# Gated cross-attention and routed experts: the last batch's chain by halves of its tokens, and weight chunks split in another order with ten staging places

**Profiler page.** One profiled execution on the slowest core, in us unless ns is written; L12 is line 12 of the kernel. 1 busy time (PEld: TensorE's weight loads), 2 busy tenths in 40 slices (PEclk: granted clock), 3 DMA queues, 4 the chain that ended last, 5 costly groups with the idle time before them and its releaser, 6 DMA issues.

```text
span 450.2 us, 9872 instructions
## 1 busy us (share of the span) xinstructions
PE 370.9 (82%) x3287; PEld 201.5 (45%) x3288; DVE 295.6 (66%) x694; ACT 189.5 (42%) x322; POOL 134.5 (30%) x106
## 2 busy tenths in 40 slices
PE   2768898898978899679689830999999999999980
PEld 1234354455633566336344520345555544555540
DVE  5397787957899679956877999355444554455540
ACT  2000552363543536447777543144444444444430
POOL 1061070001218110330205536014443433434443
PEclk9985896999888999999788965799999999999997
DMA  5994599459317938110136936278977788778664
GB/s 172 241 270 130 156 379 353 116 143 391 127 41 243 261 78 274 40 65 0 48 91 194 403 121 178 52 133 147 145 138 135 134 130 147 129 132 140 117 105 47
DMA packets 103258, 71.41 MB, mean 159 GB/s; under 512 B 72159, under 2 KB 94495, under 8 KB 103199
## 3 DMA queue, kind: packets, MB, share of 16 engines
q1 hardware_dynamic: 88230, 57.90, 47.6%
q0 software_dynamic: 7728, 11.44, 13.8%
q10 hardware_dynamic: 7260, 1.55, 2.1%
HBM read 30.26 MB, written 13.42 MB: 97 GB/s over the span
## 4 chain that ended last, share of the span: by engine, by line
PE 52%; DVE 31%; DMA 7%; issue 3%; POOL 3%; SPq 2%; ACT 1%; POOLq 0%; ACTq 0%; DVEq 0%
PE PT L1340 12%; PE PS L1340 11%; DVE MX L932 6%; PE PY L1351 4%; PE PM L1351 3%; DVE MXW L996 3%; PE PK L1254 2%; PE PY L1161 2%; PE PS L1219 2%; PE PY L1275 2%; SPq L480 2%; PE PK L1259 2%; PE PY L1353 2%; PE PM L1353 2%; DMA QS<-MT 2%
## 5 line engine op out<-in xcount | busy, mean ns | idle before, releaser
L761 ACT ACTIVATE PR<-PK 128x384 f32<-128x384 f32 (+1 forms) x128 | 66.0, 542 | 78.9 <-PE PK L1259 78.5
L710 POOL DMA_INDIRECT out<-PR,XG x39 | 60.6, 1553 | 105.4 <-DMA out<-PR,XG 67.1
L932 DVE TENSOR_REDUCE MX<-PS 128x3 f32<-128x480 f32 (+1 forms) x84 | 47.9, 598 | 17.3 <-PE PS L1219 16.7
L1254 PE MATMUL PK<-CB 128*128 128x384 bf16 (+1 forms) x128 | 48.9, 382 | 4.9 <-DMA QS<-MT 2.7
L696 POOL DMA_INDIRECT xs<-XR,POS x32 | 35.4, 1107 | 47.6 <-DVE XR L1096 35.5
L1259 PE MATMUL PK<-QS,KS 99*128 99x192 bf16 (+1 forms) x256 | 48.9, 274 | 0.0
L814 ACT ACTIVATE VA<-VA 128x512 f16<-128x512 f32 x39 | 24.6, 630 | 56.8 <-DVE VA L1121 56.8
L1124 DVE TENSOR_TENSOR VA<-VA 128x512 f16<-128x512 f32 x39 | 27.0, 692 | 27.2 <-ACT VA L814 27.2
L1275 PE MATMUL PY<-PR,VA 128*32 128x192 f32 (+1 forms) x512 | 40.6, 385 | 0.9 <-ACT PR L761 0.9
L1121 DVE SCALAR_TENSOR_TENSOR VA<-PT,DOWN,VA 128x512 f32<-128x512 f32 x20 | 15.0, 751 | 28.7 <-PE PT L1340 28.7
L1259 PEld LDWEIGHTS PK<-QS,KS 99*128 99x128 bf16 x256 | 26.4, 103 | 14.6 <-issue 3.1
(11 more groups left out here) (208 smaller groups left out, 661.5 us busy)
## 6 DMA issues: line engine op xcount, KB each, us to landing
W1S<-w SPq DMA_DIRECT2D x27, 512.0 KB, 6.3
QS<-PART SPq DMA_DIRECT2D x42, 128.0 KB, 3.7
KS<-PART SPq DMA_DIRECT2D x36, 128.0 KB, 3.6
C<-w SPq DMA_DIRECT2D x8, 512.0 KB, 5.1
VA<-w SPq DMA_DIRECT2D x5, 512.0 KB, 8.8
X<-x SPq DMA_DIRECT2D x4, 512.0 KB, 9.2
W1S<-ctx_t SPq DMA_DIRECT2D x4, 512.0 KB, 5.9
C<-ctx_in SPq DMA_DIRECT2D x4, 512.0 KB, 7.5
```

Source lines behind the costliest of these rows:

```text
L710: pool.indirect_dma_start(out[:, :], bass.IndirectOffsetOnAxis(XG[:, j, 0:1].bitcast(U32), 0), YO[:, j % 4, :], None, compute_op=ALU.add). ...
L761: nc.scalar.activation(PR[:, n % P_BUFS, 2 * pair:2 * pair + 2, 0:w], PK[pair][:, 0:2 * w].rearrange("p (h q) -> p h q", h=2), ACT.Exp).th ...
L932: nc.vector.tensor_reduce(MX[:, b % 2, t, heads.start:heads.stop:DB], max_bank(i)[0][:, 0:nh * BAND].rearrange("p (h c) -> p h c", h=nh), ...
L1254: nc.tensor.matmul(bank_, ident_b, CB[:, C_MT + c0:C_MT + c0 + w].unsqueeze(1).to_broadcast([P, 2, w]), start=True, stop=False, skip_group ...
```

**Old kernel.**

| | us |
|---|---|
| time, median of 3 runs | 452.14 (451.44 to 453.75) |
| the profiled execution, own time | 452.34 |
| its span in the trace | 450.2 |

**Reference program.**

```python
def xattn(q, k, v, W_proj, b_proj):              # q = layernorm(x), k = v = ctx
    scores = jnp.einsum('bhqd,bhkd->bhqk', qh, kh) * scale
    scores = jnp.where(dist[None, None] > WINDOW, -jnp.inf, scores)
    attn = jax.nn.softmax(scores, axis=-1)
    y = jnp.einsum('bhqk,bhkd->bhqd', attn, vh)
    return y.transpose(0, 2, 1, 3).reshape(Bsz, Tlen, N_EMBD) @ W_proj.T + b_proj

def ffn(x, Wg, W1, W2, W3):
    scores = jnp.einsum('btd,ed->bte', x, Wg)
    topk_scores, topk_idx = jax.lax.top_k(scores, K)
    topk_probs = jax.nn.softmax(topk_scores, axis=-1)
    h = jax.nn.silu(jnp.einsum('btd,eid->btei', x, W1)) * jnp.einsum('btd,eid->btei', x, W2)
    expert_out = jnp.einsum('btei,edi->bted', h, W3)
    gating = jnp.sum(one_hot(topk_idx, E) * topk_probs[..., None], axis=-2)
    return jnp.einsum('bte,bted->btd', gating, expert_out)

x = x + tanh(g_xattn) * xattn(layernorm(x), ctx, ctx, W_proj, b_proj)
x = x + tanh(g_ffn) * ffn(layernorm(x), Wg, W1, W2, W3)
```

**Modification.**

- The last batch's second layernorm, normalised rows, transposes, gate, top two, rank and gates go in two halves of its tokens; its first sends stand ahead of the second half's top two.
- ScalarE copies the last batch's transposes out of PSUM (all but the first), and writes the high half of both rows of a token in one instruction; VectorE writes both low halves, and GpSimd's copy of the low half is left out for that batch.
- The chunks of the first weight matrix alternate with those of the other two. Chunks of the latter are staged in ten places: six loaded ahead (four at unit 8 of batch 2), four behind the last attention unit. One more high half is made inside the attention (14 for 13); seven more and two low halves stand in the chain, where there were eight and six; the rest stand behind the table.
- For batch 2, normalised rows to gate are spread over more units, and the rank follows the top two by a unit. The exponential of the score difference (`ediff`) stands a step behind the top two.
- The rows that fill up an expert's region go from HBM to HBM. The last batch's `out` rows are stored from SyncE's queue, in halves. TensorE's warming matmuls behind the second projection are 8 for 26. TensorE waits for the last four low halves only ahead of the fourth hidden tile.

```diff
--- before.py
+++ after.py
@@ -59,21 +59,20 @@
-STAGES = (0, 1, 2, 0, 1, 2, 0, 1, 3, 4, 5, 6, 2, 0, 1, 3)
+X_SCALE = 2.0 ** 11
+SPLIT_ORDER = [chunk for i in range(E) for chunk in ((0, i), (1 + i // (E // 2), i % (E // 2)))]
+SPLIT_ORDER += [(w, e) for w in (1, 2) for e in range(E // 2, E)]
+STAGED = [i for i, (w, _) in enumerate(SPLIT_ORDER) if w]
+PLACES = 6
...
-    n = i - E
-    before = [m for m in range(n) if STAGES[m] == STAGES[n]]
-    return STAGES[n], len(before) + 1, before[-1] + E if before else (E - 1 if STAGES[n] == 2 else None)
-X_SCALE = 2.0 ** 11
-SPLIT_ORDER = ([(0, e) for e in range(E)] + [(w, e) for w in (1, 2) for e in range(E // 2)] +
-               [(w, e) for w in (1, 2) for e in range(E // 2, E)])
+    n = STAGED.index(i)
+    return (n, 1) if n < PLACES else (n - PLACES, 2) if n < E else (n - 2, 1) if n < E + 4 else (n - E - 2, 2)
@@ -223,9 +222,11 @@
                 steps += {0: [("wturn",)], 1: [("wcast",)]}.get(v, [])
-                if 2 <= v < 4 * NG - 1:
+                if v >= 2:
                     steps.append(("whigh", splits))
                     splits += 1
+            if b == B - 2 and v == 8:
+                steps.append(("wstage",))
             if b + 2 < B:
...
@@ -233,18 +234,23 @@
     b = B - 1
-    highs, lows = iter(range(splits, NCHUNKS)), iter(range(splits, NCHUNKS))
-    last = ["high", ("yturn", b, NG - 1), "high", ("ynorm", b, NG - 1), ("pturn", b, 0), ("pturn", b, 1), "high", "low", "low",
-            ("proj", b, 0), "high", "low", ("proj", b, 1), ("ln2", b), "high", "low", ("xn2", b), "high", "low", ("gturn", b, 0),
-            ("gturn", b, 1), "high", ("gate", b, 0), ("gate", b, 1), ("top2", b, 0), ("gates", b, 0), ("rank", b, 0),
-            "high", "low", ("scores2", b), ("top2", b, 1), ("gates", b, 1), ("rank", b, 1), ("send", b, 0),
-            ("send", b, 1), ("table",)]
+    highs, lows = iter(range(splits, NCHUNKS)), iter(range(splits - 1, NCHUNKS))
+    last = ["high", "low", ("yturn", b, NG - 1), ("ynorm", b, NG - 1), ("pturn", b, 0), ("pturn", b, 1), "high", "high", "high",
+            "low", ("proj", b, 0), ("ln2", b, 0), ("proj", b, 1), ("xn2", b, 0), ("ln2", b, 1), ("gturn", b, 0), ("xn2", b, 1),
+            "high", ("gate", b, 0), ("gturn", b, 1), ("top2", b, 0), ("ediff", b, 0), ("rank", b, 0), ("gates", b, 0),
+            ("gate", b, 1), ("send", b, 0), "high", "high", ("scores2", b), ("top2", b, 1), ("ediff", b, 1), ("rank", b, 1),
+            ("gates", b, 1), ("send", b, 1), ("table",)]
     for step in last:
...
+def by_scalar(step):
+    return step[1] < B - 2 or step[1] == B - 1 and step[:3] != ("pturn", B - 1, 0)
 def routed(b, part):
...
@@ -255,12 +261,13 @@
     steps = [[], [("yturn", b, NG - 1), ("ynorm", b, NG - 1)], [("pturn", b, 0), ("pturn", b, 1)],
-             [("proj", b, 0), ("proj", b, 1)], [("ln2", b)], [("xn2", b)], [("gturn", b, 0), ("gturn", b, 1)],
-             [("gate", b, 0), ("gate", b, 1)], [("top2", b, 0)], [("rank", b, 0), ("gates", b, 0), ("send", b, 0)]]
+             [("proj", b, 0), ("proj", b, 1)], [("ln2", b, 0)], [("xn2", b, 0)], [("gturn", b, 0), ("gturn", b, 1)],
+             [("gate", b, 0), ("gate", b, 1)], [("top2", b, 0)], [("rank", b, 0), ("ediff", b, 0)], [("gates", b, 0), ("send", b, 0)]]
     if b == B - 2:
-        steps = [[], [("yturn", b, NG - 1), ("ynorm", b, NG - 1)], [("pturn", b, 0)], [("proj", b, 0), ("pturn", b, 1)],
-                 [("proj", b, 1)], [("ln2", b)], [("xn2", b)], [("gturn", b, 0)], [("gate", b, 0)], [("gturn", b, 1)],
-                 [("gate", b, 1)], [("top2", b, 0)], [("rank", b, 0), ("gates", b, 0), ("send", b, 0)]]
+        at = {1: [("yturn", b, NG - 1), ("ynorm", b, NG - 1)], 2: [("pturn", b, 0)], 3: [("proj", b, 0), ("pturn", b, 1)],
+              4: [("proj", b, 1)], 5: [("ln2", b, 0)], 6: [("xn2", b, 0)], 8: [("gturn", b, 0)], 9: [("gate", b, 0), ("gturn", b, 1)],
+              10: [("gate", b, 1)], 11: [("top2", b, 0)], 12: [("rank", b, 0), ("ediff", b, 0)], 13: [("gates", b, 0), ("send", b, 0)]}
+        steps = [at.get(v, []) for v in range(4 * NG)]
     return steps[v] if v < len(steps) else []
@@ -274,7 +281,7 @@
             pm_use[step] = len(pm_use) + 1
-            by = "ts_ready" if step[0] in ("pturn", "gturn") and step[1] < B - 2 else "pm_free"
+            by = "ts_ready" if step[0] in ("pturn", "gturn") and by_scalar(step) else "pm_free"
             counts[by] += 1
...
@@ -338,7 +346,7 @@
         TILF, ONE8 = sb("TILF", [P, E]), sb("ONE8", [P, E])
-        late = XN[0:1, :, :, :, :].rearrange("p t b c h -> p (t b c h)")
+        late = PR[0:1, :, :, :].rearrange("p a h t -> p (a h t)")
         PAST, BEF = (late[:, NTILES * E * i:NTILES * E * (i + 1)].rearrange("p (j e) -> p j e", e=E) for i in range(2))
...
@@ -352,8 +360,12 @@
-        STAGE = [C[:, 0, :, :].rearrange("p t d -> p (t d)"), C[:, 1, :, :].rearrange("p t d -> p (t d)"),
-                 W1S[:, E, :]] + [arena[:, CHUNK * i:CHUNK * (i + 1)] for i in range(4)]
+        parts = PART[:, :, :, :, :].rearrange("p s n b t -> p (s n b t)").bitcast(F32)
+        STAGE = [XN[:, :, :, :, :].rearrange("p t b c h -> p (t b c h)")] + [
+            parts[:, CHUNK * i:CHUNK * (i + 1)] for i in range(3)] + [
+            C[:, i, :, :].rearrange("p t d -> p (t d)") for i in range(2)] + [
+            arena[:, CHUNK * i:CHUNK * (i + 1)] for i in range(4)]
         SIL = arena[:, 0:2 * FI].rearrange("p (n i) -> p n i", n=2)
...
@@ -489,11 +498,10 @@
-            queue.wait_ge(pad_in, 16)
             queue.wait_ge(ends_ready, 1)
...
                 row = queue.value_load(PPOS[0:1, e:e + 1], min_val=e * REGION, max_val=e * REGION + NTOK)
-                queue.dma_start(xs[bass.ds(row, P), :], PAD[:, e, :]).then_inc(spare_out, 16)
+                queue.dma_start(xs[bass.ds(row, P), :], pad[e]).then_inc(spare_out, 16)
...
@@ -508,6 +516,11 @@
                 sp.dma_start(CT[:, :, :], ctx_t[:, :, b * T:(b + 1) * T]).then_inc(ct_in[b], 16)
+            def stage(i):
+                w, e = SPLIT_ORDER[i]
+                sp.dma_start(STAGE[stage_of(i)[0]], (w1, w2, w3)[w][:, e].rearrange(
+                    "p b i -> p (b i)")).then_inc(stage_in[stage_of(i)[0]], 16)
...
@@ -519,27 +532,35 @@
                         "p b i -> p (b i)")).then_inc(w_raw_in[i % E], 16)
-                elif step[0] == "wturn":
+                elif step[0] == "wstage":
+                    sp.wait_ge(q_turned, 4 * B)
+                    stage(STAGED[0])
                     for side in range(2):
...
                             stacks_landed(sp, B - 1, side, half)
-                    sp.dma_start(PAD[:, :, :], pad[0:E].rearrange("e p r -> p e r")).then_inc(pad_in, 16)
-                elif step[0] == "whigh":
-                    i = step[1]
-                    w, e = SPLIT_ORDER[i]
-                    if w == 0:
-                        continue
-                    if i == E:
-                        sp.wait_ge(v_ready, B)
-                        sp.wait_ge(ts_ready, freed["gturn", B - 3, 1])
-                        sp.wait_ge(pm_free, freed["gate", B - 3, 1])
-                    stage, _, before = stage_of(i)
-                    if before is not None:
-                        sp.wait_ge(w_low, before + 1)
-                    elif stage >= 3:
-                        sp.wait_ge(pv_done, 16 * B)
-                    sp.dma_start(STAGE[stage], (w1, w2, w3)[w][:, e].rearrange(
-                        "p b i -> p (b i)")).then_inc(stage_in[stage], 16)
+                    for i in STAGED[1:4]:
+                        stage(i)
+                    sp.wait_ge(v_ready, B)
+                    sp.wait_ge(ts_ready, freed["gturn", B - 3, 1])
+                    sp.wait_ge(pm_free, freed["gate", B - 3, 1])
+                    for i in STAGED[4:PLACES]:
+                        stage(i)
+                elif step[0] == "whigh" and SPLIT_ORDER[step[1]][0] > 0:
+                    n = STAGED.index(step[1])
+                    if n < PLACES:
+                        sp.wait_ge(w_low, step[1] + 1)
+                        stage(STAGED[n + PLACES if n < E - PLACES else n + E + 2])
+                elif step[0] == "ln2" and step[1] == B - 1:
+                    t0, t1, n = routed(*step[1:])
+                    sp.wait_ge(var2_ready, n + 1)
+                    sp.dma_start(out[(B - 1) * T + t0 * P:(B - 1) * T + t1 * P, :].rearrange("(t p) d -> p t d", p=P),
+                                 X[:, TPB * (B - 1) + t0:TPB * (B - 1) + t1, :]).then_inc(x_last, 16)
+                elif step == ("yout", B - 1, NG - 1):
+                    sp.wait_ge(pv_done, 16 * B)
+                    for i in STAGED[E:E + 4]:
+                        stage(i)
                 if step[0] == "split" and step[2] == 0 and step[1] + 1 < B:
...
@@ -677,11 +699,13 @@
                     b = step[1]
-                    pool.wait_ge(var2_ready, b + 1)
```

(83 more changed lines are left out.)

**Outcome.** New time over old: 0.9876, so faster.

| | before | after |
|---|---|---|
| time, median | 452.1 us (451.4 to 453.8) | 445.88 us (444.46 to 448.60) |
| ratio to before, 95% interval | | 0.9876 (0.9838 to 0.9914) |
| the profiled execution, own time | 452.34 | 444.46 |
| its span in the trace | 450.2 | 442.1 |

Timed on another chip the changed kernel took 447.21 us (445.64 to 448.83) against 451.64 us, ratio 0.9877 (0.9826 to 0.9927). So the change is worth about 1.2%, 4.4 to 6.2 us. The two traces differ by more, 8.1 us, and not all of that is the change.

What follows compares the result with a forecast made beforehand. The last batch's attention, then the unoverlapped chain from projection to sends, then the experts after the last rows land were taken to bound the kernel: 452.1 - 3 - 3 = about 446 us, predicted 446.2 us, range 441.5 to 450.5.

Steps and rivals of the forecast that it cites:

- Step 1: Last batch's attention: wider steps remove most of TensorE's 3.0 and 2.0 us waits, about 4 us; one high half costs 1.0.
- Step 2: Serial chain from projection to sends: the last batch's sends start and end earlier, the last at about 274, saving 3 us.
- a shorter landing: Landing of the last batch's rows, after the sends: forecast to stay at 4.7 us.
- GpSimd's power of 2.0 us: In the last batch's chain: can hide for one half of the tokens, but is paid twice, 2.0 us each.
- The feared return of the gain behind the table: Six early staged chunks and nine low halves, about 11 us on VectorE, delay the experts; with low clock 454 us; slower 0.08.
- The sum: Whole kernel: 452.1 less 3 us in the attention and 3 us in the chain, about 446 us.

**Why the prediction held in its sum, and where its steps missed.**

**Main cause.** The change took the kernel from 452.1 to 445.9 us, and on another chip from 451.6 to 447.2. Most of that hangs on two parts of it that are worth something only together: batch 2's transposes of normalised rows stand a unit later on TensorE, and the chunks of the first matrix alternate with the others. With the first part taken back the kernel took 449.9 us, with the second taken back 451.2, and the first added alone to the kernel before gave 452.2 us beside 452.3; the second was not added alone. The reason is two waits that lie over the same microseconds in the kernel before. ScalarE's high half of a chunk of the first matrix had to wait for VectorE's low half of the one before, and VectorE was busy with the norm of batch 2, so the exponentials queued behind it came late. ScalarE in the kernel before, and the low half that it waited for:

```profile
214.61 1.07 ACT L761 ACTIVATE PR<-PK 128x512 f32<-128x512 f32 x2
217.30 1.15 ACT L790 ACTIVATE W1S<-W1S,UP 128x1024 f16<-128x1024 f32 x1 [1.62 <-DVE W1S L1033]
218.35 0.85 ACT L761 ACTIVATE PR<-PK 128x384 f32<-128x384 f32 x2
```

```profile
215.99 1.28 DVE L1033 SCALAR_TENSOR_TENSOR W1S<-W1S,UP 128x1024 f16<-128x1024 f32 x1
```

TensorE in its turn stopped 3.0 us for the normalised rows. Both waits lie over the same microseconds of VectorE's chain. The norm itself, in the kernel before (chain of waits, 212 to 222 us):

```profile
214.15 1.32 DVE ST L979 x4
...
216.16 2.02 POOL RS L681
...
218.21 1.55 DVE XN L991 x4
...
219.80 1.12 PE PT L1303 x4
```

With the steps widened alone, TensorE stopped 2.1 us for the exponentials instead. With the wide spacing but the old order it did the same. With the new order but the old spacing it stopped 3.7 us for the rows. With both, the stop for the rows is 2.0 us and those for the exponentials ahead of the scores come to 0.3 us over the whole attention. Removing one of two waits that cover the same time leaves the other.

By stretches, of the 82.8 us from the start of the last batch's attention to TensorE's first matmul behind the last landing, the change took 6.4 us in one trace of the changed kernel (5.3 in the attention, 1.1 behind it) and 3.2 in another (1.2 and 2.0). The old order of chunks also cost 1.6 to 1.8 us behind the attention, where ScalarE's copy of the rows waited 2.2 us. The other parts of the change (ten staging places, ScalarE's copies, padding rows from HBM to HBM, fewer warming matmuls) were never taken back one by one, so what each is worth stays open.

**Step 1, the attention: most of TensorE's waits of 3.0 and 2.0 us should go, about 4 us, less 1.0 us for one more high half.** The place was right, the mechanism was half of it. The wait for the rows only shrank to 2.0 us: with the new order of chunks it was 3.7 us at the old place and 2.0 us one unit later. The wait for the selections stayed at 2.0 us. The forecast named the spacing and left out the order of the chunks, whose waits (ScalarE for VectorE's low halves, 3.4 us in all over the last batch's attention, the longest 1.6) were the other half. The net of 3 us came out as 5.3 us in one trace and 1.2 in another.

**What the clock adds.** The span between those figures goes with TensorE's clock. In the changed kernel it was granted in full until about the end of the 2.0 us wait for the rows and then fell to 1.2 GHz; in one trace full clock was back after about 3 us, in another of the same kernel after about 11, and the attention took 39.6 and 43.7 us. In the variant with batch 2's gates and sends a unit earlier the same wait of 2.0 us was followed by no fall at all. The kernel before had 13.7 us at 1.2 GHz in the attention. With equal time at the lower clock (13.7 us in both) the change shows 1.2 us in the attention. The page "TensorE: Matmul & The Clock Gate" of the Trainium skill, section "What's actually happening", puts it that "the default state is throttled, and activity releases the throttle". The falls here came at idle spells of 2 to 3 us, which agrees; but the granted clock of 0.86 and 0.66 over the same instructions shows that the length of the fall is not a property of the kernel alone. Whether the change makes the short spell likelier, two traces of 3.4 us and two of 13.7 among the changed kernel and its near variants do not settle. The gain as a whole is not the clock's: at the same mean granted clock over the execution, 0.906 to 0.913, ten executions of the kernel before took 451.0 to 454.7 us and three of the changed kernel 447.1 to 448.6.

**Step 2, the chain: 3 us less, as the last batch's sends start and end 3 us earlier.** This step failed: the trace gained 1.1 us (2.0 in the second trace), and 0.6 of it is a shorter landing, which the forecast had kept at 4.7 us. Counted from the last product's copy, the last send started 0.5 us earlier (1.4 in the second trace). The forecast took VectorE's work as what sets the first half, and GpSimd as free. It also counted two low halves of chunks ahead of the first half's sends and one between the halves, against one afterwards; by the traces VectorE made five and one between the last product's copy and the sends, and two in the kernel after. What VectorE gained was about what it said: the variances were there 8.5 us after the last product's copy, instead of 11.2 us before. But the same change put batch 2's gates and sends a unit later and ended the attention earlier, so that GpSimd, with eight sends of mostly 0.97 us and 0.30 us between them, was still at them for 2.9 us when the variances were there. With those gates and sends one unit earlier the chain fell from 36.8 to 33.3 us (1.4 of it because the attention ended later), and the kernel took 445.1 us. From the end of batch 2's last send to TensorE's first matmul behind the last landing it was 25.2 to 25.6 us in every kernel with the new chain and the new order, wherever the attention had ended: that send is where the chain begins.

**A term of it: GpSimd's power of 2.0 us (the variances to the power of -0.5), paid twice.** It was 0.74 and 0.69 us, each over two columns instead of four. Before, it stood beside a low half on VectorE:

```profile
255.05 1.28 DVE L1033 SCALAR_TENSOR_TENSOR KS<-VA,UP,KS 128x1024 f16<-128x1024 f32 x1
```

```profile
255.22 2.01 POOL L681 TENSOR_TENSOR RS<-VE,HALF 128x4 f32<-128x4 f32 x1 [3.86 <-DVE VE L984]
```

With VectorE idle the same power of four columns took 1.05 us (the kernel with the norm in one piece). The page "SBUF — State Buffer" of the Trainium skill, section "Who interferes with whom", says that a VectorE instruction with two SBUF inputs contends with a GpSimd instruction that reads SBUF. The 2.01 us beside a low half, which reads two, and 1.05 us with nothing beside it agree. So a low half moved out of the chain takes 1.28 us off VectorE, and the one beside the power about 1 us off the power as well.

**Halving the norm.** Not a step of its own in the forecast, but the change's most visible part. Put back in one piece, with transposes, gate and top two left in halves, the kernel took 446.3 us beside 447.2: no loss. The first power waits for GpSimd's sends of batch 2 either way.

**The feared return of the gain behind the table** did not come. The last low half ended at about 279.6 us, and VectorE's first product of the experts still waited 0.56 us for TensorE. From TensorE's first matmul behind the landing to the end it was 168.3 us before and 168.6 after.

**The sum** of 446.2 us, from 3 us in each of two places, met 445.9 us with an attention that gave more than forecast, helped by the clock, and a chain that gave less. It was right in which stretches and in which direction. That the number came out within 0.3 us is luck in part: the two misses have opposite signs, and the changed kernel's second median was 447.2.

**What to carry to other kernels.**

When a stalled engine waits for a long chain elsewhere, list every wait that ends within the same microseconds, also those of engines that only feed it: taking one away may be worth nothing, and taking both everything. When a chain is made shorter, look at what the shared engine at its first step (here GpSimd with the last batch's sends) is doing at the new, earlier time. And compare two traces stretch by stretch with the granted clock beside them: here 2 us of 8.1 lay ahead of the change, and one kernel's own attention moved by 4 us.

**What the runs showed of the hardware.**

- The same wait of 2.0 us in the same kernel was followed by about 3 us at 1.2 GHz in one execution and 11 in another, and by none in a near variant; the kernel's times of 444.5 to 448.8 us go with mean granted clocks of 0.925 to 0.901.
- GpSimd's power of 128x4 numbers took 1.05 us with VectorE idle and 2.0 us beside a `scalar_tensor_tensor` of two SBUF inputs; beside a `tensor_reduce` it was 1.05 us as well:

```profile
166.51 1.05 POOL L681 TENSOR_TENSOR RS<-VE,HALF 128x4 f32<-128x4 f32 x1 [14.63 <-DVE VE L984]
```

- An indirect send of 128 rows occupied GpSimd for mostly 0.97 us (0.96 to 2.12), with 0.30 us to the next. Eight of batch 2's in a row took 11.6 us in the kernel after, and the power behind them in GpSimd's order started when the last was done.
